# A perceiver block on one core: query/key parts stored once, query biases as row products, phi turned on the host

## What was changed

Each stage's three parts are stored once (384 KB), and three loads of 3, 2 and 1 parts spread them onto the partitions. For queries the parts lie in reverse order, so that every load is a contiguous run of slots. The store of the next stage is issued ahead of the loads of a stage, and stage 2's load and stage 3's store move into the second block. The tile that holds the parts (`first`) now outlives the first block. The query biases become a product of the normed rows with a row `bk Wq`, summed on VectorE. The statistics and norms of batches 1 to 3, and their transposes, are spread over the first batch's chunks. x, Wq with Wk, the three bias vectors and phi_w are reordered on the host, and phi is loaded turned, straight to where it is used, once the first rows are no longer read.

```diff
 def store_parts(sp, kept, qk_dram, parts, s):
     rows, _ = qk_stage(s)
     sp.wait_ge(kept.sem["low_g"], s + 1)
+    sp.dma_start(qk_dram[rows, s // 4].rearrange("r p t -> p r t"), parts).then_inc(kept.sem[f"parts_out{s % 2}"], 16)
-    first = 0
-    for r in range(NPART):
-        count = NPART - r
-        part = parts[:, r:r + 1, :].broadcast_to([P, count, HALF]) if rows < DH else parts[:, 0:count, :]
-        sp.dma_start(qk_dram[rows, s // 4, first:first + count].rearrange("r p t -> p r t"),
-                     part).then_inc(kept.sem[f"parts_out{s % 2}"], 16)
-        first += count
 def stack_rows(sp, kept, qk_dram, q_rows, k_rows, s):
     rows, _ = qk_stage(s)
-    sp.wait_ge(kept.sem[f"parts_out{s % 2}"], 16 * NPART * (s // 2 + 1))
+    sp.wait_ge(kept.sem[f"parts_out{s % 2}"], 16 * (s // 2 + 1))
     to = q_rows if rows < DH else k_rows
-    sp.dma_start(to[0:ROWS, heads_of(rows), :],
-                 qk_dram[rows, s // 4].rearrange("r (i h) t -> (r i) h t", i=HD)).then_inc(kept.sem[f"rows_in{s}"], 16)
+    first = 0
+    for count in range(NPART, 0, -1):
+        slots = slice(NPART - count, NPART) if rows < DH else slice(0, count)
+        sp.dma_start(to[first * HD:(first + count) * HD, heads_of(rows), :],
+                     qk_dram[rows, s // 4, slots].rearrange("r (i h) t -> (r i) h t", i=HD)).then_inc(kept.sem[f"rows_in{s}"], 16)
+        first += count
...
 # cross_attention, sync
-            sp.dma_start(x_sb[:, 0:QT, :], x[0:1].rearrange("b (q p) d -> p (b q) d", p=P)).then_inc(x_in[0], 16)
-            weight("q", Wq, wqk_in)
-            weight("k", Wk, wqk_in)
-            per_row("q", bq, bqk_in)
-            per_row("k", bk, bqk_in)
+            sp.dma_start(x_sb[:, 0:QT, :], x_rows[:, 0:QT, :]).then_inc(x_in[0], 16)
+            sp.dma_start(w_qk_nat, w_qk_rows).then_inc(wqk_in, 16)
+            sp.dma_start(bias_all[:], b_rows).then_inc(bqk_in, 16)
...
-                stack_rows(sp, kept, qk_dram, q_rows, k_rows, s)
-            store_parts(sp, kept, qk_dram, parts(3), 3)
+                if s < 2:
+                    stack_rows(sp, kept, qk_dram, q_rows, k_rows, s)
...
 # cross_attention, tensor: bias products
-            for k, (w, by) in enumerate((("k", "q"), ("q", "k"))):
-                for a in range(DH):
-                    for c in range(DH):
-                        nc.tensor.matmul(pO[1][:, DH * k + a:DH * k + a + 1], w_nat[w][:, c, a * P:(a + 1) * P], bias[by][:, c:c + 1],
-                                         start=c == 0, stop=c == DH - 1)
+            for a in range(DH):
+                for c in range(DH):
+                    nc.tensor.matmul(pO[1][:, a:a + 1], w_nat["k"][:, c, a * P:(a + 1) * P], bias["q"][:, c:c + 1],
+                                     start=c == 0, stop=c == DH - 1)
...
+            for c in range(DH):
+                last = nc.tensor.matmul(bk_row, bk_wide[:, c, :], w_nat["q"][:, c, :], start=c == 0, stop=c == DH - 1)
...
             queries(0)
-            query_biases(0, QT, pO[1])
             pe.wait_ge(qklo_v, DH)
-            pe.wait_ge(qbk_v, 1)
             for c in range(NCH):
                 score(0, c)
-                if c < 3:
-                    pe.wait_ge(h1T_a, c + 1)
-                    transpose_h(c + 1, pO[0])
+                if 4 <= c < 7:
+                    pe.wait_ge(h1T_a, c - 3)
+                    transpose_h(c - 3, pO[0])
...
-                if c == 3:
-                    pe.wait_ge(h1T_a, B)
-                    query_biases(QT, TT, pO[0])
...
 # cross_attention, vector
+            def query_bias(b):
+                tiles = slice(QT * b, QT * (b + 1))
+                at_least(dve, qsum_v, b)
+                nc.vector.tensor_tensor(by_row, h_nat[:, tiles, :], bk_row.unsqueeze(1).broadcast_to([P, QT, D]), ALU.mult).then_inc(qprod_v, 1)
+                dve.wait_ge(qprod_v, b + 1)
+                nc.vector.reduce_sum(qbk[:, tiles], by_row, axis=AX.X).then_inc(qsum_v, 1)
...
 # self_attention, sync
+            stack_rows(sp, kept, qk_dram, *first_rows(kept), 2)
+            store_parts(sp, kept, qk_dram, parts_in(kept.first, 3), 3)
             stack_rows(sp, kept, qk_dram, *first_rows(kept), 3)
+            store_parts(sp, kept, qk_dram, parts[:, 0, :, :], 4)
             for s in range(4, 8):
-                store_parts(sp, kept, qk_dram, parts[:, s - 4, :, :], s)
+                if s < 7:
+                    store_parts(sp, kept, qk_dram, parts[:, s - 3, :, :], s + 1)
                 stack_rows(sp, kept, qk_dram, q_late, k_late, s)
-            sp.dma_start(phi_nat, phi_w.rearrange("(k p) d -> p k d", p=P)).then_inc(phi_in, 16)
+            sp.wait_ge(s_mm, 3 * 2 * NG)
+            sp.dma_start(kept.front[:], phi_turned).then_inc(phi_in, 16)
...
 # self_attention, tensor: the eight transpose_phi calls and their waits go (ScalarE's and VectorE's phi_turned copies too)
-                if i == 8:
-                    pe.wait_ge(phi_in, 16)
-                    pe.wait_ge(out_v, 1)
-                    transpose_phi(0)
...
                 if i == 9:
-                    pe.wait_ge(phi_v, 2)
+                    pe.wait_ge(out_v, 1)
                     project_out(1)
...
                 if i == 13:
-                    pe.wait_ge(phi_a, 4)
+                    pe.wait_ge(out_v, 2)
                     project_out(2)
```

More of the change, by code:

```diff
@@ L59 @@
     back: object
+    first: object
     phib: object
@@ L77, with carried_tensors @@
     h2: object
-def carried_tensors(nc, st, bank, front, back, phib, wide, turned):
+def carried_tensors(nc, st, bank, front, back, first, phib, wide, turned):
     def right(name, shape, dt=F32):
@@ L89, in place @@
         return flat[:, first:first + a * b].rearrange("p (a b) -> p a b", a=a)
-    return Carried(bank=bank, wide=wide, sem={n: st.enter_context(nc.semaphore(n)) for n in SIGNALS}, front=front, back=back, phib=phib,
+    return Carried(bank=bank, wide=wide, sem={n: st.enter_context(nc.semaphore(n)) for n in SIGNALS}, front=front, back=back, first=first, phib=phib,
                    w_qkv=right("w_qkv", [P, DH, 3 * D]), w_proj=right("w_proj", [P, DH, D]), b_qk=right("b_qk2", [P, 2 * DH]),
@@ L111, in first_rows, with parts_in, part_slot @@
     return tuple(a[:].bitcast(BF16).rearrange("p (h t) -> p h t", h=NH) for a in (kept.front, kept.back))
+def parts_in(flat, s):
+    first = (0, 1, 0, 1)[s] * NPART * HALF // 2 + s // 2 * 5 * HALF
+    return flat[:, first:first + NPART * HALF // 2].bitcast(BF16).rearrange("p (c t) -> p c t", c=NPART)
+def part_slot(s, r):
+    return NPART - 1 - r if qk_stage(s)[0] < DH else r
 def store_parts(sp, kept, qk_dram, parts, s):
@@ L218, in cross_attention @@
         w_by_head = sb("w_by_head", [P, DH, 2 * D])[:]
-        scores = (sb("scores", [P, NCTX])[:], kept.back[:])
+        scores = (kept.first[:], kept.back[:])
         ctxT_hi = sb("ctxT_hi", [P, RING, DH, CH], F32R)
@@ L226, in cross_attention @@
         qk_lo = sb("qk_lo", [P, DH, S], F32R)
-        bias = {w: sb(f"b_{w}", [P, DH]) for w in "qkv"}
+        bias_all = sb("b_qkv", [P, 3, DH])
+        bias = {w: bias_all[:, k, :] for k, w in enumerate("qkv")}
         early = kept.phib[:].bitcast(F32)
@@ L236, in cross_attention @@
         rstd = sb("rstd", [P, TT])
-        small = sb("small", [P, 2 * DH + 1])
+        small = sb("small", [P, DH + 1])
         qbk = sb("qbk", [P, TT])
@@ L288, in parts @@
         def parts(s):
-            first = (0, 1, 0, 1)[s] * NPART * HALF // 2 + s // 2 * 5 * HALF
-            return scores[0][:, first:first + NPART * HALF // 2].bitcast(BF16).rearrange("p (c t) -> p c t", c=NPART)
+            return parts_in(scores[0], s)
         def rest(s):
@@ L377, in _, with first_scale @@
             pool.wait_ge(ident_ok, 2)
-            for k, tiles in enumerate((slice(0, QT), slice(QT, TT))):
+            def first_scale(k, tiles):
                 pool.wait_ge(ve_v, k + 1)
@@ L420, in low_part @@
                 pool.wait_ge(middle_a, s + 1)
-                nc.gpsimd.tensor_tensor(parts(s)[:, 2, :], rest(s), parts(s)[:, 1, :], ALU.subtract).then_inc(low_g, 1)
+                nc.gpsimd.tensor_tensor(parts(s)[:, part_slot(s, 2), :], rest(s), parts(s)[:, part_slot(s, 1), :], ALU.subtract).then_inc(low_g, 1)
             last = NCH * LAST
@@ L720, in high_part @@
                 act.wait_ge(qk2_mm, s + 1)
-                nc.scalar.activation(parts(s)[:, 0, :], pS[s % 2][:], ACT.Identity, bias=kept.b_qk[:, rows:rows + 1]).then_inc(high_a, 1)
+                if s == 2:
+                    act.wait_ge(exp_a, QT * NCH * LAST + QT * (NCH - 1))
+                nc.scalar.activation(parts(s)[:, part_slot(s, 0), :], pS[s % 2][:], ACT.Identity, bias=kept.b_qk[:, rows:rows + 1]).then_inc(high_a, 1)
             def middle_part(s):
                 act.wait_ge(rest_v, s + 1)
-                nc.scalar.copy(parts(s)[:, 1, :], rest(s)).then_inc(middle_a, 1)
```

(83 more changed lines are left out.)

107 lines of the change are left out of this document (40 added, 67 removed).

## The program it belongs to

```python
# x: 4x256x256, ctx: 4x4096x256, float32
def xattn(x, ctx):                     # x is layernormed
    q, k, v = x @ Wq.T + bq, ctx @ Wk.T + bk, ctx @ Wv.T + bv
    attn = softmax(q @ k.T / 16)
    return (x + attn @ v) @ Wo.T + bo
def attn(x):                           # 16 heads of 16, causal
    q, k, v = split(x @ c_attn_w + c_attn_b)
    p = softmax(mask(q @ k.T / 4))     # heads 0..2 weigh one region of keys by 1.6 and renormalise
    return (p @ v) @ c_proj_w + c_proj_b
def ffn(x):                            # soft mixture: 64 experts x 32 slots, phi_w 2048x256
    logits = x @ phi_w.T + phi_b
    D, C = softmax(logits, over slots), softmax(logits, over experts)
    X = tanh(norm(clip(D.T @ x)))
    return C @ (X @ expert_w + expert_b)
x = x + xattn(norm(x), ctx)
x = x + attn(norm(x))
x = x + ffn(norm(x))
```

## Where the time went without the edit

| | before |
|---|---|
| median of 3 runs | 599.92 us |
| profiled execution | 600.41 us |
| its span | 598.6 us |
| PE busy | 564.1 us (94%) |
| DVE, ACT, POOL busy | 346.4, 362.3, 333.3 us |
| DMA on queue 1 | 71.74 MB, 37.7% of 16 engines |
| HBM read, written | 64.38, 7.35 MB |

### One profiled run, no edit

How to read it: one execution, slowest core, us unless ns; L and a number is a source line. 1 busy time by engine, 2 the same in 40 slices (tenths; PEclk the granted TensorE clock), 3 DMA queues, 4 the chain that set the end, 5 groups by cost and what they waited for, 6 DMA issues and landing times. The chain is left out here.

```text
span 598.6 us, 9730 instructions
## 1 busy us (share of the span) xinstructions
PE 564.1 (94%) x3484; PEld 449.9 (75%) x3484; DVE 346.4 (58%) x702; ACT 362.3 (61%) x1004; POOL 333.3 (56%) x256
## 2 busy tenths in 40 slices
PE   5899999999999999998898689989999999999998
PEld 5787899899989999887666467445555787677787
DVE  3534434446444634743777588697998998525100
ACT  1433865665764876872797587338999894654300
POOL 1654798648666674754469475133354789916000
PEclk9988999999999999999899799999999999999999
DMA  7350454463442433176057600400000644968100
GB/s 259 136 212 35 155 198 152 153 207 142 152 168 104 154 128 97 60 226 184 2 159 209 197 1 1 141 2 0 1 1 1 119 93 152 293 205 267 36 12 25
DMA packets 44293, 72.36 MB, mean 121 GB/s; under 512 B 4435, under 2 KB 35027, under 8 KB 43478
## 3 DMA queue, kind: packets, MB, share of 16 engines
q1 hardware_dynamic: 44246, 71.74, 37.7%
HBM read 64.38 MB, written 7.35 MB: 120 GB/s over the span
## 5 line engine op out<-in xcount | busy, mean ns | idle before, releaser
L384 POOL TENSOR_TENSOR ctxT_lo<-front,ctxT_hi 128x1024 fp32r<-128x1024 f32 x32 | 76.7, 2399 | 62.7 <-ACT ctxT_hi L675 62.7
L389 POOL TENSOR_TENSOR ctx_lo<-ctx_in,ctx_hi 128x1024 fp32r<-128x1024 f32 x32 | 76.7, 2400 | 16.4 <-ACT ctx_hi L680 16.4
L504 PE MATMUL ps<-ctx_hi,pT_hi 128*128 128x256 f32 x256 | 75.4, 295 | 1.8 <-DVE pT_lo L835 1.8
L506 PE MATMUL ps<-ctx_hi,pT_lo 128*128 128x256 f32 x256 | 72.4, 283 | 0.0
L505 PE MATMUL ps<-ctx_lo,pT_hi 128*128 128x256 f32 x256 | 72.3, 283 | 0.0
L1677 POOL TENSOR_TENSOR disp<-disp,dinv 128x512 f32<-128x512 f32 x32 | 33.6, 1051 | 52.2 <-DVE dinv L1960 52.0
L827 DVE TENSOR_SCALAR_CACHE_REDUCE scores<-ps,qbk 128x512 f32<-128x512 f32 x32 | 24.0, 751 | 63.6 <-PE ps L474 61.3
L1740 PE MATMUL ps<-front,turned 128*128 128x512 f32 x128 | 60.2, 591 | 0.0
L699 ACT CAST pT_hi<-ps 128x512 fp32r<-128x512 f32 x64 | 34.1, 591 | 42.0 <-PE ps L486 42.0
L1788 PE MATMUL ps<-front,comb 128*128 128x256 f32 x256 | 57.8, 381 | 0.0
L1788 PEld LDWEIGHTS ps<-front,comb 128*128 128x128 f32 x256 | 47.6, 190 | 7.6 <-issue 1.6
(11 more groups left out here) (234 smaller groups left out, 1366.1 us busy)
## 6 DMA issues: line engine op xcount, KB each, us to landing
front<-in_ctx_turned_dram SPq DMA_DIRECT2D x32, 512.0 KB, 4.2
ctx_in<-in_ctx_dram SPq DMA_DIRECT2D x32, 512.0 KB, 3.3
back<-in_L_ffn_expert_w_dram SPq DMA_DIRECT2D x11, 1024.0 KB, 5.4
turned<-in_L_ffn_expert_w_dram SPq DMA_DIRECT2D x5, 1024.0 KB, 7.2
disp<-qk_parts_dram SPq DMA_DIRECT2D x4, 768.0 KB, 5.7
disp<-in_L_ffn_phi_w_dram SPq DMA_DIRECT2D x1, 2048.0 KB, 11.0
front<-in_L_ffn_expert_b_dram SPq DMA_DIRECT2D x4, 512.0 KB, 10.8
qk_parts_dram<-scores SPq DMA_DIRECT2D x4, 384.0 KB, 5.1
```

Source lines behind the costliest of these rows:

```text
L384: nc.gpsimd.tensor_tensor(ctxT_lo[:, n % RING, :, :], turned_in[:, n % SLOTS, :, :], ctxT_hi[:, n % RING, :, :].bitcast(F32), ALU.subtract ...
L389: nc.gpsimd.tensor_tensor(ctx_lo[:, m % RING, :], ctx_in_sb[:, m % SLOTS, :], ctx_hi[:, m % RING, :].bitcast(F32), ALU.subtract).then_inc( ...
L504: nc.tensor.matmul(pO[q][:, 0:D], pT_hi[:, c % 2, q, cols], hi, start=c == 0 and j == 0, stop=False)
L506: last = nc.tensor.matmul(pO[q][:, 0:D], pT_lo[:, c % 2, q, cols], hi, start=False, stop=c == NCH - 1 and j == J - 1)
```

## On the chip

The edit saved 3.7% of the run time.

| | before | after |
|---|---|---|
| median | 599.69 us (4 runs, 598.08 to 603.24) | 578.39 us (4 runs, 577.67 to 578.72) |
| profiled execution | 600.41 us | 578.70 us |
| its span | 598.6 us | 576.8 us |
| PE busy | 564.1 us | 545.4 us |
| HBM written | 7.35 MB | 4.21 MB |

The kernel is faster: ratio 0.9634, with a 95% interval of 0.9595 to 0.9673. That is 21.3 us between the medians and 21.8 us between the spans.

What follows compares the result with a forecast made beforehand. TensorE was taken to bound the kernel. Gains of 4 (start), 3.5 (late rows), 1 (block's start) and 6 us (phi) summed to 14.5 us, from 599.9 to about 585.5 us; forecast 586.0 us, range 578 to 594.

Steps and rivals of the forecast that it cites:

- The first batch: Kernel start: one-column bias products leave, a 256-column product row comes back, the weight wait shrinks; net 4 us.
- VectorE has room for what it gets: Kernel start: VectorE gets about eight more passes, for which it was said to have room.
- the sum: Whole kernel: 4 (start) + 3.5 (late query/key rows) + 1 (block's start) + 6 (turned phi) = 14.5 us gained.
- The wait for the first weights: Kernel start: TensorE's 6.0 us wait for key weights shrinks by at most 1 us; the merged load still brings 512 KB.
- The block's start: Second block's start: TensorE's 2.8 us wait may shrink by 1 us, since the sync engine leaves the first block earlier.
- The late rows: Self-attention: TensorE's two waits for late query/key rows, 5.7 us together, shrink by 3.5 us.
- the two means that I named: Late query/key rows: storing each part once, and issuing the next store ahead of the load; together 3.5 us.
- phi: Self-attention: turned phi removes 32 TensorE transposes, at most 8.7 us, and the waits before them; 6 us taken.
- waits for VectorE's projection add: Ahead of phi's transposes: 2.8 us of TensorE's waits were read as waits for this add; part moves to remaining projections.
- The strongest way to a slower time: Late rows: loads held behind next stores and three small-row loads could double the 5.7 us wait, ending at 606 us.

## Review

### Why the prediction was right in direction and too small in size

The change made the kernel 21.3 us faster, from 599.69 to 578.39 us (ratio 0.9634, interval 0.9595 to 0.9673). I had said faster by 14 us, to 586 us, at least 578. The measured time lies at the range's very edge, and the ratio applied to the 599.92 us that I started from gives 577.96 us, just outside it.

**The first batch was said to give 4 us and gave 12.1.** This is the step that failed, and it is the main cause of the measured outcome. I summed what leaves TensorE's queue (one-column bias products, 40 passes; the eight that left the start took 1.8 us, where I had read 1.7) and wrote that VectorE has room for what it gets. I did not ask what VectorE does ahead of the first eviction of scores. Before the change six norms of later batches stood there, 6.06 us from 20.94 to 26.94 us; after it the first eviction starts at 19.68 us. The first score that waits for an eviction started at 27.83 us before and at 20.58 us after: 7.3 of the 12.1 us were gained by then. The other 4.9 came later: 24 one-column passes (3.0 us) and seven pairs of score matmuls at half clock behind them (2.9 us), less about 1 us for transposes that now stand there.

**What the runs showed in its place is the order of VectorE's work.** With the statistics and norms of later batches put back in their old place, and no work added, the kernel took 591.77 us (ratio 0.9862), 13.7 us of the gain by ratios, and the score behind the first eviction started at 30.26 us, 9.7 us later. With only the statistics put back it took 581.62 us, and that score started 3.7 us later. So the norms alone hold it back by 6.0 us (TensorE waits 6.3 us for the eviction against 0.3), and by 8.2 us with the score matmuls that then run at a granted clock of 0.50. The 3.7 us of the statistics lie ahead of the first score, where TensorE ran at half pace; why is open. With the one-column products put back at all three places and the norms left spread, the score behind the first eviction started at 22.79 us: 2.2 us later than in the changed kernel, but 5.0 us sooner than before the change, with as many one-column products in TensorE's queue.

**The wait in the old trace did not show it.** Before the change TensorE waited only 0.9 us for that eviction, because its own queue was late too: its first score started at 21.13 us, and the first four pairs of score matmuls took 3.55 us together and not 1.9. A wait of 0.9 us says how much one engine is behind the other, not how much both could give up together. The products alone cost 8.5 us by ratios (585.36 us), where the trace shows 4.9 us up to the second batch; with products and norms both back the kernel took 592.67 us, 14.9 us more by ratios, and not the 22 us of the two added. Between the first scores of the two batches they do add (2.7, 8.2 and 10.6 us with both). How the two share the start is not settled, since the pace ahead of the first score differed from variant to variant (first score at 16.2 to 20.5 us).

**The clock: a second miss, only in part explained.** In the kernel before, the stretch after 24 one-column passes ran at a granted clock of 0.50 (42.6 to 48.0 us), some 3 us that the sum did not hold. I took the narrow products for the reason. Twelve of them put back cost 8.7 us by ratios and the same twelve with 128 columns 7.3 us, with intervals of 0.6% each way. Of the four profiled executions with 24 one-column passes there, the clock fell behind them in two and stayed at full pace in the other two. That narrow products lower the clock is therefore not shown; that TensorE lost clock there before the change, and does not lose it after, is.

**The wait for the first weights was said to shrink by at most 1 us.** It grew from 6.0 to 6.6 us: one load of 512 KB landed no sooner than two of 256 KB.

**The block's start was said to give 1 us and gave 2.3.** TensorE's wait there went from 2.8 to 0.6 us. I gave as reason that the sync engine leaves the first block earlier. That holds, but not through the load and the store that move to the second block: with these put back in the first block and the single stores kept, the wait stayed at 0.5 us. So it is the single store: before, three issues, 2.07 us together from 272.6 us on, were the last thing in the first block, and TensorE started at 275.3 us.

**The late rows were said to give 3.5 us and gave more.** The two waits for them shrank from 5.7 to 2.3 us, 3.4 us as forecast, and the stretch from the second block's start to the last of them by 4.8 us. That one also lost a stretch at half clock (291 to 294 us before the change). Another 2.2 us came in the group right behind, which the sum did not hold: the old wait of 5.3 us was followed by about 6 us at a granted clock of 0.50. Of the two means that I named, the smaller stores did most. With the old order of stores and loads alone put back, the waits came to 3.2 us, so the order is worth 0.9 us of wait and the single stores 2.5. In time the order is not shown to matter: 581.9 us, 3.4 us more by ratios, an interval that touches no loss, and 0.7 us by marks up to the mixture.

**phi was said to give 6 us and gave about 1.5 to 2.** Between the last late rows and the mixture's first wide product the kernel gained 3.7 us, but 2.2 of them lie in the group that ran at half clock behind the old wait; the rest of phi's groups gained 1.5. Two things were too large in the sum. The 2.8 us that I read as waits for VectorE's projection add count the wait of the weight load and that of the matmul behind it; TensorE's matmuls waited 1.3 us. And the transposes stood where TensorE now waits: from 300 to 357 us it waits 2.5 us in 7 waits for ScalarE's exponentials, where it had no such wait from 300 us on before the change. With phi turned by TensorE again the kernel took 584.45 us, 6.2 us more by ratios, but 2.5 us of that are a new wait for phi to land, and about 1 us lies in the mixture.

**The strongest way to a slower time did not happen.** Holding each load behind the next store did not starve TensorE: it waits 1.4 and 0.9 us for the two late pairs, where it waited 0.3 and 5.3 us before. The wait for the first pair did grow by 1.1 us, but TensorE had come to it 14.8 us sooner.

### What to carry to other kernels

Where one engine waits little for another at the start of a phase, look at both queues ahead of that point: a short wait may join two long ones, and a change that shortens one side only may gain little. Work that is needed later (here norms of later batches) belongs behind the first operation that releases the bound engine; no wait of TensorE for the moved norms shows in the trace after. When a wait is removed, count the matmuls behind it at both clock levels: waits of 5.3, 6.3 and 6.3 us in three traces here were each followed by 5 to 6 us at half the clock. When parts of a change are put back one by one, compare the starts of equal matmuls next to the times, since a stretch that no variant touched differed by up to 5 us.

### What the runs showed of the hardware that I had not expected

**Small VectorE passes between float32 tiles in SBUF waited out GpSimd's passes.** The six norms (128x256) need 0.40 us each, but took 6.06 us before the change and 6.15 us when put back, beside GpSimd passes of 2.4 us. Before the change the first norm took 2.38 us and the second 2.47, next to GpSimd passes that began at 20.80 and 23.12 us; the other four took 1.37 us together. One line's durations (min/median/max ns) in the variant with the norms early:

```profile
L808 DVE TENSOR_SCALAR wide<-x_sb,phib,rstd x8: 399/404/2516, 7.3 to 29.0; 128x256 f32<-128x256 f32 x8
```

Even a pass over two columns took 1.58 us in the changed kernel, ending at 19.64 us, about where the first of GpSimd's passes that began at 17.20 us ends (2.4 us each):

```profile
18.06 1.58 DVE L825 TENSOR_SCALAR qbk<-qbk,small 128x2 f32<-128x2 f32 x1
```

The Trainium skill's page "SBUF — State Buffer", section "Who interferes with whom", states that VectorE and GpSimd share one pair of ports by an exclusive lock, that a tensor_scalar can take it in a two-port mode, and that the one that comes second waits for the whole instruction. The traces here agree: a maximum of 2516 ns against a median of 404 ns, about one GpSimd pass of 2.4 us in between. By that rule, as an estimate from the median, the norms would cost 6 x 0.40 = 2.4 us and not 6.1 where GpSimd rests; after the change, in chunks 3 and 4, two of them take 0.73 us together. That the norms ran in a two-port mode no trace here shows.

**The pace of TensorE and the granted clock of the records disagree at the kernel's start.** Eight passes of 256 columns took 1.97 us in the changed kernel, but 3.60 us in the variant with the statistics early, 3.55 us with the norms early and 3.75 us before the change, while the granted clock in the records was 1.00 in all. TensorE's own instructions up to there are the same in the first three. Five profiled executions share the changed kernel's whole start (its own and those with twelve products behind chunk 3, of either width, with the old store order, and with phi turned on TensorE), and all took 1.96 to 1.97 us; both with the statistics early took 3.55 and 3.60. So it looks tied to the variant and not to the run; how is open. The Trainium skill's page "TensorE: Matmul & The Clock Gate", section "What's actually happening", states that how many matmuls run slowly at a kernel's start varies from run to run. A small such variation is in these five (3.43 to 3.75 us for the very first eight passes, 0.60 to 1.06 us for the four transposes behind them); the larger difference is not explained by it. Read the pace from the spacing of equal matmuls there, not from the clock's row.
